# Spike counts taken by VectorE straight from the PSUM bank, per sequence, with new places in the order of work

## What was changed

ScalarE's step `y` and the tile `y_sb` go. VectorE gets a step `y` for each sequence, which waits for the bank and makes the five comparisons on the sequence's 256 columns, reading `y` from the bank each time and adding up in the tile `count`. TensorE may use that bank again when the fifth comparison is done (`reader_done`). `xadd` reads `count` and writes `total`, and takes over the wait for the previous chunk's `x1`. The tables of places are replaced throughout, and so are the numbers of the dummy matmuls (`WARM`) that TensorE makes in gaps at the end.

```diff
 EACH_SEQUENCE = {
-    PE: {"xnT": 2.33, "rope0": 3.1, "rope1": 3.17, "rope2": 5.03, "V": 5.33, "rope3": 6.57, "fc0": 7.64,
-          "rope4": 7.8, "fc1": 9.6, "y": 11.2},
-    ACTS: {"lna": 1.19, "xnT": 1.62, "V": 5.63, "fc0": 6.47, "fc1": 8.88, "y": 10.65},
+    PE: {"xnT": 2.14, "rope0": 2.93, "rope1": 3.18, "rope2": 4.82, "V": 5.92, "rope3": 6.29, "fc0": 7.57,
+          "rope4": 7.83, "fc1": 9.56, "y": 11.88},
+    ACTS: {"lna": 1.19, "xnT": 1.46, "V": 5.15, "fc0": 6.76, "fc1": 8.3},
+    DVE: {"ln": -0.02, "xnT": 2.08, "rope0": 3.08, "rope1": 4.15, "rope2": 5.89, "rope3": 7.37, "rope4": 8.4,
+          "y": 11.7},
...
 EACH_CHUNK = {
-    PE: {"att0/0": 24.85, "att1/0": 24.98, "att0/1": 30.47, "att1/1": 31.35, "x1t": 32.26, "zhT": 36.54,
-          "zT": 40.15, "k": 42.81, "v": 45.75, "r": 45.81, "my": 46.17, "x2": 51.65, "x2t": 52.84, "gT": 57.48,
-          "kk0": 59.36, "kk1": 60.43, "kk2": 61.27, "gr": 61.95, "kk3": 62.7, "kv0": 64.75, "kv1": 65.06},
+    PE: {"att0/0": 24.85, "att1/0": 24.99, "att0/1": 30.49, "att1/1": 30.49, "x1t": 32.3, "zhT": 36.97,
+          "zT": 40.21, "k": 42.81, "v": 45.74, "my": 46.15, "r": 46.65, "x2": 51.55, "x2t": 52.71, "gT": 57.66,
+          "kk0": 59.82, "kk1": 60.54, "kk2": 61.35, "gr": 61.96, "kk3": 62.84, "kv0": 64.89, "kv1": 64.94},
...
-    DVE: {"lif0": 12.31, "lif1": 16.8, "xadd": 17.71, "x1/0": 24.22, "x1/1": 32.04, "x1s": 33.01, "mix": 38.82,
+    DVE: {"xadd": 16.98, "x1/0": 25.56, "x1/1": 31.77, "x1s": 33.69, "mix": 41.13, "wkv0": 44.17, "wkv1": 44.67,
...
-WARM = {"warm0": 10, "warm1": 1, "warm2": 8, "warm3": 7, "warm4": 8, "warm5": 1, "warm6": 3, "warm7": 1}
+WARM = {"warm0": 3, "warm1": 7, "warm2": 1, "warm3": 2, "warm4": 6, "warm5": 1, "warm6": 3, "warm7": 1}
...
-"y": (y_ready, NB, b + 1),
+"y": (lif_step, NB * LIF_OPS, (b + 1) * LIF_OPS),
...
-                    elif name == "y":
-                        w = full(it, chunk, step)
-
-                        wait(act, lif_step, it.count(chunk, LIF_OPS, 0))
-                        act_fn(y_sb[:, b * S:(b + 1) * S], w[:, 0:S], ACT.Copy).then_inc(y_ready, 1)
...
-            def lif(it, chunk, part):
-
-                if part == 0:
-                    dve.wait_ge(y_ready, it.count(chunk, NB, NB))
-
-                    wait(dve, x1_ready, it.count(chunk, NB, 0))
-                for n in range(part * 3, min(LIF_STEPS, part * 3 + 3)):
-                    if n == 0:
-                        ts(total[:], y_sb[:], LEVELS[n], None, ALU.is_gt).then_inc(lif_step, 1)
-                    else:
-                        dve.wait_ge(lif_step, it.count(chunk, LIF_OPS, n))
-                        stt(total[:], y_sb[:], LEVELS[n], total[:], ALU.is_gt, ALU.add).then_inc(lif_step, 1)
+            def spikes(it, chunk, step, b):
+                w, r = full(it, chunk, step), slice(b * S, (b + 1) * S)
+
+                wait(dve, xadd_done, it.count(chunk, 1, 0))
+                ts(count[:, r], w[:, 0:S], LEVELS[0], None, ALU.is_gt).then_inc(lif_step, 1)
+                for n in range(1, LIF_STEPS):
+                    dve.wait_ge(lif_step, it.count(chunk, NB * LIF_OPS, b * LIF_OPS + n))
+                    stt(count[:, r], w[:, 0:S], LEVELS[n], count[:, r], ALU.is_gt, ALU.add).then_inc(lif_step, 1)
...
                     elif name == "xadd":
-                        dve.wait_ge(lif_step, it.count(chunk, LIF_OPS, LIF_OPS))
+                        dve.wait_ge(lif_step, it.count(chunk, NB * LIF_OPS, NB * LIF_OPS))
                         dve.wait_ge(xcm_in, it.count(chunk, 16, 16))

-                        stt(total[:], total[:], 1.0 / LIF_STEPS, x_cm[:], ALU.mult, ALU.add).then_inc(xadd_done, 1)
+                        wait(dve, x1_ready, it.count(chunk, NB, 0))
+                        stt(total[:], count[:], 1.0 / LIF_STEPS, x_cm[:], ALU.mult, ALU.add).then_inc(xadd_done, 1)
```

More of the change, by code:

```diff
@@ L69 @@
 LAGS = {
[L70 to L73, removed]
+    PE: {"weigh": (-3.59, 4.94, 4.81, 3.16), "score": (0.01, 0.01, 0.01, 0.01), "turn": (3.47, 2.49, 3.13, 2.64)},
+    ACTS: {"exps": (-0.08, -0.77, 0.15, -0.79), "copy": (2.49, 1.7, 2.28, 2.29), "leave": (11.21, 4.18, 8.48, 4.1)},
+    DVE: {"top": (-0.11, -1.03, 0.44, -0.52), "rden": (0.96, 0.42, 1.63, 0.78)},
+    POOL: {"norm": (0.43, 0.55, 1.56, 1)},
     SP: {},
@@ L76 @@
 EACH_SEQUENCE = {
-    PE: {"xnT": 2.33, "rope0": 3.1, "rope1": 3.17, "rope2": 5.03, "V": 5.33, "rope3": 6.57, "fc0": 7.64,
-          "rope4": 7.8, "fc1": 9.6, "y": 11.2},
-    ACTS: {"lna": 1.19, "xnT": 1.62, "V": 5.63, "fc0": 6.47, "fc1": 8.88, "y": 10.65},
-    DVE: {"ln": 0.14, "xnT": 2.18, "rope0": 3.64, "rope1": 4.08, "rope2": 5.93, "rope3": 6.8, "rope4": 8.38},
-    POOL: {"ln": 0.2, "rope0": 3.6, "rope1": 5.72, "rope2": 5.92, "fc0": 7.38, "rope3": 8.22, "rope4": 8.27,
-          "fc1": 9.4},
@@ L83 @@
-    SP: {"ln": 0.07, "rope0": 1.77, "rope1": 4.54, "rope2": 5.33, "rope3": 7.71, "rope4": 8.26},
+    PE: {"xnT": 2.14, "rope0": 2.93, "rope1": 3.18, "rope2": 4.82, "V": 5.92, "rope3": 6.29, "fc0": 7.57,
[3 more added lines that the diff above has]
+          "y": 11.7},
+    POOL: {"ln": 0.04, "rope0": 3.42, "rope1": 5.7, "rope2": 6.12, "rope3": 6.33, "fc0": 7.58, "rope4": 9.29,
+          "fc1": 9.57},
@@ L84 @@
+    SP: {"ln": -2.18, "rope0": 2.16, "rope1": 4.54, "rope2": 5.29, "rope3": 7.76, "rope4": 8.26},
 }
 EACH_CHUNK = {
-    PE: {"att0/0": 24.85, "att1/0": 24.98, "att0/1": 30.47, "att1/1": 31.35, "x1t": 32.26, "zhT": 36.54,
-          "zT": 40.15, "k": 42.81, "v": 45.75, "r": 45.81, "my": 46.17, "x2": 51.65, "x2t": 52.84, "gT": 57.48,
-          "kk0": 59.36, "kk1": 60.43, "kk2": 61.27, "gr": 61.95, "kk3": 62.7, "kv0": 64.75, "kv1": 65.06},
-    ACTS: {"x1t": 31.65, "x1n": 35.43, "zhT": 36.28, "zT": 40.05, "v": 45.36, "wkv2": 45.67, "r": 46.7,
-          "x2": 51.48, "x2t": 51.9, "x2n": 52.95, "gT": 58.09, "kk0": 59.26, "kk1": 59.72, "kk2": 61.46,
-          "gr": 61.47, "kk3": 62.24},
@@ new lines @@
+    ACTS: {"x1t": 31.39, "x1n": 35.43, "zhT": 36.71, "zT": 39.57, "wkv2": 45.91, "v": 46.14, "r": 47.06,
+          "x2": 50.63, "x2t": 50.7, "x2n": 54.25, "gT": 58.09, "kk0": 59.29, "kk1": 59.44, "kk2": 61.3,
+          "gr": 61.75, "kk3": 62.49},
+    DVE: {"xadd": 16.98, "x1/0": 25.56, "x1/1": 31.77, "x1s": 33.69, "mix": 41.13, "wkv0": 44.17, "wkv1": 44.67,
+          "my": 47.28, "wkv3": 47.31, "wkv4": 48.1, "wkv6": 49.87, "wkv5": 50.21, "wkv7": 50.65, "x2s": 53.23,
+          "gmix": 58.49, "kv1": 66.11, "fin": 69.93},
@@ L98 @@
+    POOL: {"x1s": 34.98, "diff": 37.02, "wkv2": 46.21, "wkv4": 48.37, "x2s": 52, "fx": 52.53, "gT": 57.7,
+          "kk0": 60.79, "kk1": 60.89, "kk2": 61.04, "kk3": 61.68},
+    SP: {"cm": 0, "fin": 71.23},
 }
 HEAD = {
[L100 to L109, removed]
+    PE: {"xnT/0": -10.12, "rope0/0": -9.32, "rope1/0": -7.56, "rope2/0": -3.67, "rope3/0": -3.67, "rope4/0": -3.12,
+          "V/0": -2.46, "warm6": -1.87, "warm7": -1.09, "fc0/0": 1.38, "fc1/0": 1.53, "y/0": 4.43, "dft0": 6.87,
+          "dft1": 7.71, "dft2": 9.11},
@@ new lines @@
+    ACTS: {"lna/0": -14.32, "xnT/0": -8.75, "V/0": -5.57, "fc0/0": 0.91, "fc1/0": 1.4, "dft0": 4.7, "dft1": 7.46,
+          "dft2": 9.99},
+    DVE: {"ln/0": -16.36, "cut0": -15.91, "xnT/0": -11.95, "cut1": -9.95, "rope0/0": -8.83, "rope1/0": -7.34,
+          "rope2/0": -7.11, "rope3/0": -3.3, "cut2": -1.41, "rope4/0": -0.97, "cut3": -0.06, "y/0": 4.84},
+    POOL: {"ln/0": -22.08, "rope0/0": -11.74, "rope1/0": -10.15, "rope2/0": -10.1, "rope3/0": -6.79,
+          "rope4/0": -3.58, "fc0/0": 1.56, "fc1/0": 2.19},
@@ L110 @@
+    SP: {"load0": -12.81, "load1": 2.82, "load3": 3.14, "load4": 11.52, "load2": 14.88},
 }
 TAIL = {
-    PE: {"x1t@0": 4.27, "x2": 4.48, "x2t": 5.54, "gT": 9.01, "x1t@1": 9.42, "warm0": 9.75, "zhT@0": 15.16,
[7 rows of a table removed]
-    ACTS: {"x1t@0": 3.59, "x2": 4.66, "x2t": 4.86, "x1n@0": 5.53, "x2n": 6, "gT": 8.45, "zhT@0": 8.52,
[6 rows of a table removed]
-    DVE: {"wkv6": 0.71, "wkv5": 0.93, "wkv7": 2.52, "x1s@0": 4.07, "x2s": 4.43, "gmix": 9.08, "x1s@1": 11.5,
[5 rows of a table removed]
-    POOL: {"fx": 1.98, "x1s@0": 5.71, "x2s": 7.02, "gT": 8.36, "x1s@1": 12.62, "diff@0": 14.49, "kk0": 16.05,
[4 rows of a table removed]
@@ L138 @@
-    SP: {"fin": 19.3, "fin@0": 46.26, "fin@1": 48.62},
+    PE: {"x1t@0": 2.99, "x2": 4.85, "x2t": 5.99, "warm0": 8.89, "gT": 9.07, "x1t@1": 9.79, "zT@0": 12.18,
[7 rows of a table added]
+    ACTS: {"x1t@0": 4.39, "x2": 5.22, "x2t": 5.59, "x2n": 5.95, "x1n@0": 7.58, "gT": 8.51, "zhT@0": 8.72,
[6 rows of a table added]
+    DVE: {"wkv6": 1.45, "wkv5": 1.66, "wkv7": 1.72, "x1s@0": 3.46, "x2s": 4.67, "gmix": 9.58, "x1s@1": 11.38,
[5 rows of a table added]
+    POOL: {"fx": 2.75, "x1s@0": 5.14, "x2s": 8.09, "gT": 8.42, "diff@0": 12.71, "x1s@1": 12.89, "kk0": 13.03,
[4 rows of a table added]
+    SP: {"fin": 20.61, "fin@0": 47.06, "fin@1": 51.63},
@@ L385, in two_layers @@
         hid0 = sb("hid0", [P, NF, S])
```

(15 more changed lines are left out.)

## The computation

```python
h = square(relu(x @ W_fc.T))          # 512 hidden channels
y = h @ W_proj.T
# five steps of a neuron: mem = 0.9 * mem + y - reset; spike when mem > 1
x1 = x + attention(LN(x)) + sum(spikes, axis=steps) / 5
```

## The kernel as it stood

| what | value |
|---|---|
| time, median of 3 (range) | 709.45 us (709.33 to 710.06) |
| profiled execution: time, span | 711.51 us, 709.7 us |
| TensorE matmul busy | 657.7 us (93%) |
| ScalarE busy | 504.7 us (71%) |
| VectorE busy | 495.6 us (70%) |
| GpSimd busy | 480.2 us (68%) |
| mean granted TensorE clock | 0.981 |

### Profiler output for the unedited kernel

The page is one execution under the profiler, slowest core; times in us unless marked ns, Lnnn a source line. Parts: engine busy times, 40 slices in busy tenths (PEclk is TensorE's granted clock), DMA queues, the critical chain, the costliest instruction groups (busy, mean ns, idle before and its releaser), DMA issues. The chain is left out here.

```text
span 709.7 us, 15072 instructions
## 1 busy us (share of the span) xinstructions
PE 657.7 (93%) x4328; PEld 459.8 (65%) x4328; DVE 495.6 (70%) x1211; ACT 504.7 (71%) x1619; POOL 480.2 (68%) x476
## 2 busy tenths in 40 slices
PE   4598999899999999999999999999999999997856
PEld 4476777667756777567756777567756777555444
DVE  6365655688658885778659885778658885675762
ACT  1378776877797777877797777877797777874422
POOL 3375847576887678686887678686787678645443
PEclk9799999999999999999999999999999999999979
DMA  4232312030211202020211202020211202000000
GB/s 129 79 90 72 98 42 65 9 79 19 53 31 41 72 17 64 8 79 24 52 30 40 70 18 63 9 80 22 53 29 41 70 21 56 2 16 0 1 15 15
DMA packets 35463, 31.50 MB, mean 44 GB/s; under 512 B 6112, under 2 KB 32480, under 8 KB 35424
## 3 DMA queue, kind: packets, MB, share of 16 engines
q1 hardware_dynamic: 35424, 31.03, 16.3%
HBM read 7.94 MB, written 2.10 MB: 14 GB/s over the span
## 5 line engine op out<-in xcount | busy, mean ns | idle before, releaser
L1171 POOL TENSOR_TENSOR probs<-probs,rden 128x512 f32<-128x512 f32 x192 | 205.8, 1078 | 104.6 <-DVE rden L1010 104.6
L793 ACT ACTIVATE probs<-s_bank,negmax 128x256 f32<-128x256 f32 (+1 forms) x512 | 208.5, 437 | 55.8 <-DVE negmax L953 55.8
L953 DVE TENSOR_REDUCE negmax<-s_bank 128x2 f32<-128x512 f32 (+1 forms) x192 | 123.5, 685 | 102.7 <-PE s_bank L617 102.6
L809 ACT ACTIVATE probsT<-t_bank 128x512 f32<-128x512 f32 x192 | 115.5, 627 | 18.6 <-PE t_bank L629 18.6
L612 PE MATMUL s_bank<-k_rot,q_rot 64*128 64x256 f32 (+1 forms) x1024 | 111.1, 347 | 14.0 <-ACT probs L793 7.9
L612 PEld LDWEIGHTS s_bank<-k_rot,q_rot 64*128 64x128 f32 x1024 | 76.9, 190 | 64.3 <-issue 50.3
L793 ACT ACTIVATION_READ_ACCUMULATOR probs<-s_bank,negmax 128x1 f32 x512 | 114.1, 223 | 0.0
L629 PE MATMUL t_bank<-ident,probs 128*128 128x128 f32 x768 | 111.7, 274 | 2.0 <-POOL probs L1171 2.0
L1178 POOL TENSOR_TENSOR direct<-direct,crossed 128x512 f32<-128x512 f32 x80 | 101.2, 1274 | 10.8 <-DVE crossed L1028 9.2
L629 PEld LDWEIGHTS t_bank<-ident,probs 128*128 128x128 f32 x768 | 88.9, 140 | 24.7 <-issue 19.2
L647 PE MATMUL o_bank<-probsT,v_sb 128*64 128x256 f32 (+1 forms) x640 | 104.6, 440 | 0.3
(11 more groups left out here) (157 smaller groups left out, 1235.0 us busy)
## 6 DMA issues: line engine op xcount, KB each, us to landing
q_rot<-direct SPq DMA_DIRECT2D x256, 64.0 KB, 2.0
k_rot<-direct SPq DMA_DIRECT2D x64, 64.0 KB, 2.0
x_tok<-in_x_rows SPq DMA_DIRECT2D x16, 128.0 KB, 2.6
x_cm<-in_x_cols SPq DMA_DIRECT2D x8, 256.0 KB, 3.1
out_cols<-fin SPq DMA_DIRECT2D x7, 256.0 KB, 2.1
o_T<-in_wq SPq DMA_DIRECT2D x1, 512.0 KB, 4.5
wo<-in_wo SPq DMA_DIRECT2D x1, 512.0 KB, 3.8
rot<-in_rot SPq DMA_DIRECT2D x1, 384.0 KB, 5.0
```

The lines of the kernel that those rows point to most:

```text
L793: ins = act_fn(p[:, i, :], s[:, i, :], ACT.Exp, bias=negmax[:, u % S_BUFS, i:i + 1], accum_out=den[:, u % P_BUFS, i:i + 1])
L809: act_fn(probsT[:, u % PT_BUFS, :], t_bank[u % T_BUFS][:], ACT.Copy).then_inc(pt_done, 1)
L953: nc.vector.tensor_reduce(negmax[:, u % S_BUFS, 0:n], heads(s_bank[u % S_BUFS], n), AX_X, ALU.max, negate=True).then_inc(negmax_done, 1)
L1171: tt(p, p, rden[:, u % P_BUFS, 0:n].unsqueeze(2).broadcast_to([P, n, 512 // n]), ALU.mult).then_inc(normed_p, 1)
```

## On the chip

Slower: a run takes 2.1% more time than it did.

The changed kernel takes 724.90 us (median of four runs, 722.58 to 725.35) against 709.43 us on the same chip: a ratio of 1.0206 (95% interval 1.0187 to 1.0225), 15 us slower.

A forecast was written before the change was run, and what follows sets the result against it. The prediction took TensorE to bound the steady chunks; ScalarE's relief wins 0.2 us a chunk, 1.5 us in all, VectorE's added 1.0 us a chunk fits its room, and the last 50 us count zero, giving 708.0 us, range 704.0 to 712.5.

The forecast's parts named there:

- That TensorE bounds the steady chunks, so that about 1.2 us a chunk can be won at most: Steady chunks: TensorE is busy 75.8 of 77.0 us at full clock, so at most about 1.2 us a chunk can be won.
- That VectorE has room, since it waits 52.7 us for scores in 360 us: VectorE, 360 us of the kernel before: its 52.7 us of waiting for scores leaves room for 1.0 us more a chunk.
- That the new order counts for nothing but an error in the last 50 us: Whole kernel: the new order enters only in the last 50 us, put at zero with an error of 3 us.
- That VectorE gets 1.0 us more a chunk: VectorE, each chunk: ten 256-column operations from the bank cost 4.2 us against 3.2 us for five wide ones, 1.0 us added.
- That a quarter of TensorE's waits for exponentials comes back, through ScalarE's relief: Each chunk: ScalarE loses 0.77 us of copies; of TensorE's 0.7 us exponential waits 0.2 us returns, 1.5 us in all.
- That the last 50 us change by nothing, with an error of 3 us: Last 50 us, TensorE busy 33.9: no spike count or copy, only a new order; zero change, error 3 us.
- That the kernel is slower, 713.5 us, if the bank of y is held so long, with its third next use 1.47 units later, that TensorE waits about half a microsecond a chunk for it: Eight chunks: bank held 2.1 us instead of 0.39, VectorE about 1.5 us late; 713.5 us; slower by over 0.2%: 0.29.

## Looking back

### Why the forecast of a small gain was wrong

The change was forecast to give 708.0 us and it gave 724.9 us against 709.4 before, a ratio of 1.0206 (1.0187 to 1.0225).

**The main cause.** About half of the loss, 7.7 of 15 us, comes from VectorE's counting of the first sequence of each chunk: with four of its five comparisons left out, and the second sequence still counted in full, the changed kernel took 717.2 us instead of 724.9. Leaving four out of both sequences gave 716.4, so the second sequence's comparisons are worth 0.9 us. The two differ in what stands behind them in VectorE's list. The first sequence's five operations, 2.2 us, run just ahead of score maxima, a layer norm, additions and a reciprocal, up to the remainder `xnT_rest` that opens TensorE's next products; in that stretch the kernel before had 1.5 us in which VectorE waited for scores, and the changed kernel has none. The second sequence's counts come where VectorE waited for scores anyhow (2.29 us before, at the same point of the chunk; 2.21 us for y's matmuls now). The old counting could run later, from ScalarE's copy, with no product waiting behind it; counting from the bank must run soon after y.

The counts are not alone in that stretch. In the new places an addition in it, into `quot`, takes 1.79 us instead of 0.69. TensorE's wait for `xnT_rest` in the steady chunks, the fourth to the seventh, shows the two together: 0.26 us a chunk with neither (the kernel before), 0.68 with the counts alone (new counting, old places), 0.69 to 0.72 with the longer addition alone (the new places with the old counting, or with one comparison in the first sequence), and 1.75 with both. Either one by itself lengthens this wait by less than 0.5 us, both together by 1.5. (That the addition's length makes its part was not tried by itself.) Nor was the kernel before run with fewer comparisons; TensorE waited there for `xnT_rest` 0.26 us a chunk, and 1.17 us in all.

The other part, 5.6 us at one comparison a sequence (716.4 against 710.75 us), comes with the new places. Of the 6.0 us between the spans of these two profiled executions, 0.7 arise ahead of the fourth chunk, 2.7 in the four steady chunks (80.5 against 79.8 us each), and 2.6 from the eighth chunk's first score maximum to the end. In every kernel with the new places TensorE waits 0.9 us a steady chunk for probabilities that GpSimd has still to scale, in none with the old ones; but with one comparison the waits for ScalarE that went away were as long (0.86 us), and what lengthens the chunk is 0.46 us more for `xnT_rest` and about 0.25 us of TensorE's busy time. Which of the new places does this, and what lengthens the end, was not isolated by a run. The two parts aren't simply added: with the new places and the old counting the kernel took 725.8 us, as much as the changed one, and with the old places and the new counting 719.4 us. So in the new places the old way of counting was no faster, and the new way lost 8.8 us in the old places, where it was alone.

**That TensorE bounds the steady chunks, so that about 1.2 us a chunk can be won at most.** This held. It also meant that the change could lose far more than it could win, since whatever made TensorE wait would count in full: its idle time went from 1.17 to 2.66 us a chunk.

**That VectorE has room, since it waits 52.7 us for scores in 360 us.** This is the step that failed first. The wait was summed over many places, and only 1.5 us of some 11.7 a chunk (52.7 us over 4.5 chunks) lay in the stretch in which the first sequence's counts had to run. A total of idle time says how much work an engine could still take somewhere, not whether it can take it here.

**That the new order counts for nothing but an error in the last 50 us.** This failed too. The forecast had no term for the new order in the steady chunks, and gave no reason for that. There it cost 1.9 us a chunk with the old counting (81.7 against 79.8), and the kernel took 725.8 against 710.75 us.

**That VectorE gets 1.0 us more a chunk.** The price of the counts was right (0.424 us each against 0.42), the term was not: VectorE's busy time grew by 2.65 us a chunk. The counts are only 0.4 us of it, because one of the old ones had been stretched as well (3.81 us measured a chunk, not 3.2). Nearly all the rest is three steps that grew longer in the new order: the addition into `quot` by 1.10 us, the mixing ahead of the RWKV products (`mixed`) by 1.0, the step `xadd` by 0.16. They have two inputs in SBUF and fell beside operations of GpSimd. The addition started 0.02 us after a GpSimd product that ran 1.27 us, and took 1.79 us instead of 0.69, so it ended 0.54 us behind the product. The Trainium skill, page "SBUF — State Buffer", section "Who interferes with whom", states that a VectorE instruction with two SBUF inputs contends with a GpSimd instruction that reads SBUF, and that one with at most one such input, outside VectorE's two-port modes, does not. The trace agrees as far as it goes: the four comparisons that add up, with one SBUF input, took 424 ns at the least and 425 at the most in 64 instances, of which 12 ran beside GpSimd's scaling of probabilities, while the old ones from `y_sb` and `total` took up to 1,411. But not every overlap costs: in the kernel before, the addition into `quot` ran for 0.5 us beside a GpSimd operation on two columns (`small`) and still took 0.69 us.

**That a quarter of TensorE's waits for exponentials comes back, through ScalarE's relief.** All of these waits went, 0.64 us a chunk, but the relief alone does not explain it: with the new counting in the old places, where ScalarE makes no copy either, they were still 0.60 us a chunk, and with the old counting in the new places 0.30. About half of them went with the new places alone, the other half where the new counting was added to these. ScalarE's busy time fell by 0.12 us a chunk, not by 0.77, as some of its other operations took longer.

**That the last 50 us change by nothing, with an error of 3 us.** TensorE is busy 33.83 us of the last 50 now and 33.92 before; from the eighth chunk's first score maximum to the end the kernel lost 2.6 us. That is within the error, but every kernel with the new places lost there (149.0 to 150.7 us against 146.6).

**That the kernel is slower, 713.5 us, if the bank of y is held so long, with its third next use 1.47 units later, that TensorE waits about half a microsecond a chunk for it.** The bank was held, but TensorE waited for it once, 1.2 us, in the whole execution. (A unit of 79.8 us in 24 is 3.3 us, so 1.47 units are 4.9 us and not 4.7, which changes nothing.) VectorE's lateness reached TensorE by another way, through what stood behind the counts in its list.

Part of the loss in the steady chunks is TensorE's clock. In each of these chunks the changed kernel has one wait of 1.7 to 1.8 us for `xnT_rest`. Just after two of these four waits, at 255.2 and 419.0 us, the granted clock stood at half, 1.2 instead of 2.4 GHz, for 3.4 us each; the two chunks with such a fall took 83.1 us, the two without 81.5, so the falls cost 1.6 us each. These are the stretches ahead of and within the first fall (the last but two of the columns is the clock):

```profile
250.00:255.20 5.20, 3.36 (x32) 2.27 (x30) 5.20 (x9) 2.79 (x14) 4.91 (x5) 1.00 0.00 0
255.20:258.60 3.40, 3.40 (x16) 3.08 (x15) 3.37 (x8) 1.62 (x7) 1.11 (x2) 0.50 0.00 0
```

The kernel before has no fall in these chunks, nor has the one with a single comparison in the first sequence. A change of one place that brought the wait for `xnT_rest` down to 0.26 us took these falls away too, and its time was still 724.9 us: VectorE then finished `rwkv`, the result of the RWKV block's time mixing, later and TensorE waited 0.74 us a chunk for that, every chunk took 81.4 us, and 2.9 us more were lost ahead of the steady chunks and at the end. Shortening one wait did not help where an engine was late with a whole stretch.

### What to carry to other kernels

Before work is given to an engine that "has room", find the stretch in which it must run and read that engine's idle time there, between the new work and the next thing that the bounding engine takes from it. Reading a result straight from a PSUM bank saves a copy, but it binds the reader to the moment at which the bank is filled; a copy also buys the freedom to do the work later. When an order of work is set anew, look for operations whose own duration changed: here an addition of VectorE with two SBUF inputs took 0.69 us in one order and 1.79 us in the other, beside a product of GpSimd.

### What the runs showed of the hardware that was not expected

The place of a loop's code can cost more than the change under study. With the new counting in the old places, VectorE's loop has 273 recorded instructions; the kernel took 736.8 us, and 42 packets came in on an instruction queue. With 16 small instructions more ahead of the loop, and the loop the same, it took 719.4 us and 21 packets. In the slow form VectorE stood still twice, for 1.5 to 1.8 us, behind the jump back to the loop's start, in every steady chunk. The changed kernel has a loop of the same length that starts 12 recorded instructions further on than the slow form's, and it was spared. The Trainium skill, page "Runtime: NRT & Kernel Launch", section "Instruction fetch mechanics", states that a taken branch whose target isn't in the current window forces a DMA fetch before execution goes on; the stalls behind the jump and the doubled packets agree with it.
